# One-core vision tower: the first ffn layer's 192 inputs sliced 128 and 64 instead of 96 and 96

### What is the reference?

```python
h = h + attn(layernorm(h))            # 12 heads of 16, quantised weights and activations
xn = layernorm(h)
cls_tokens, patch_tokens = xn[:, :6], xn[:, 6:]
patch_out = gelu(patch_tokens @ moe0_W1 + moe0_b1) @ moe0_W2 + moe0_b2     # 192 -> 768 -> 192
# the 6 class tokens: pairs of 5 experts (192 -> 768 -> 192) and a gate
out = h + concatenate([cls_out, patch_out], axis=1)
```

### What was edited?

The normed tokens xn get 64 further columns, a copy of their last 64, so that their transposed second slice holds inputs 128 to 191 twice, on partitions 0 to 63 and 64 to 127. The weights of those 64 inputs are stored with even blocks of columns on the lower half and odd blocks on the upper. `hidden_pair(i)` multiplies 128 inputs of two blocks one after the other, then the 64 of each from its own half. The six calls of `hidden` become three of `hidden_pair`, at other places in the order. The class tokens, the experts' and the gate's weights take the same slices, with zeros set by GpSimd under the second.

```diff
-        mw1_sb = sb("mw1_sb", [96, KC, HID])
+        mw1_sb = sb("mw1_sb", [128, HID])
+        mw1_hi = sb("mw1_hi", [128, NF // 2, 128])
...
-        xn = sb("xn", [128, NC, C])
-        xnT = [sb(f"xnT{i}", [96, KC, N]) for i in range(2)]
+        xn = sb("xn", [128, NC, 256])
+        xnT = [sb(f"xnT{i}", [128, 2, N]) for i in range(2)]
...
-            sp.dma_start(mw1_sb[:, :, :], mw1).then_inc(s_fw, 16)
+            sp.dma_start(mw1_sb[0:96, :], mw1[:, 0, :]).then_inc(s_fw, 16)
+            sp.dma_start(mw1_sb[96:128, :], mw1[0:32, 1, :]).then_inc(s_fw, 16)
+            for odd in range(2):
+                sp.dma_start(mw1_hi[64 * odd:64 * (odd + 1), :, :],
+                             mw1[32:96, 1, :].rearrange("p (f s n) -> p s f n", s=2, n=128)[:, odd]).then_inc(s_fw, 16)
...
-                sp.dma_start(aw1_sb[:, :, :, :], aw1).then_inc(s_ew, 16)
+                sp.wait_ge(s_rest, 2)
+                to = aw1_sb[:, :, :].rearrange("p k (e n) -> p k e n", e=NEXP)
+                sp.dma_start(to[0:96, 0], aw1[:, :, 0, :]).then_inc(s_ew, 16)
+                sp.dma_start(to[96:128, 0], aw1[0:32, :, 1, :]).then_inc(s_ew, 16)
+                sp.dma_start(to[0:64, 1], aw1[32:96, :, 1, :]).then_inc(s_ew, 16)
...
+                if t == 0:
+                    pool.wait_ge(s_fps, Z_STEPS)
+                    pool.wait_ge(s_wt, 8)
+                    pool.memset(aw1_sb[:, 1, :], 0.0).then_inc(s_rest, 1)
+                    pool.memset(gw_sb[:, 1, :], 0.0).then_inc(s_rest, 1)
...
-                    nc.scalar.copy(xnT[par][:, :, :].rearrange("p k n -> p (k n)"), PS[0:96, 4, :]).then_inc(n_tc, 1)
+                    nc.scalar.copy(xnT[par][:, :, :].rearrange("p k n -> p (k n)"), PS[:, 4, :]).then_inc(n_tc, 1)
...
-                    last.then_inc(xn_done, 1)
+                    last.then_inc(xn_part, 1)
+                    wait(dve, xn_part, at(0))
+                    V.tensor_copy(xn[:, :, C:256], xn[:, :, 128:C]).then_inc(xn_done, 1)
...
-                def hidden(f):
+                def hidden_pair(i):
                     if ffn:
-                        if f < 2:
-                            wait(pe, n_tc, at(-1))
-                            if back:
-                                wait(pe, o_sbd, at(0))
-                            elif f == 1:
-                                wait(pe, gelud[NF - 1], at(-2))
-                        else:
-                            wait(pe, gelud[f - 2], at(-1))
-                        for k in range(KC):
-                            last = mm(PS[:, 4 + f % 2, NCLS:N], mw1_sb[:, k, 128 * f:128 * (f + 1)], xnT[par][:, k, NCLS:N],
-                                      k == 0, k == KC - 1)
-                        last.then_inc(f1[f], 1)
+                        for f in (2 * i, 2 * i + 1):
+                            if f < 2:
+                                wait(pe, n_tc, at(-1))
+                                if back:
+                                    wait(pe, o_sbd, at(0))
+                                elif f == 1:
+                                    wait(pe, gelud[NF - 1], at(-2))
+                            else:
+                                wait(pe, gelud[f - 2], at(-1))
+                            mm(PS[:, 4 + f % 2, NCLS:N], mw1_sb[:, 128 * f:128 * (f + 1)], xnT[par][:, 0, NCLS:N], True, False)
+                        for odd in range(2):
+                            f, half = 2 * i + odd, slice(64 * odd, 64 * (odd + 1))
+                            mm(PS[:, 4 + f % 2, NCLS:N], mw1_hi[half, i, :], xnT[par][half, 1, NCLS:N], False, True)\
+                                .then_inc(f1[f], 1)
...
                 ints_in()
-                hidden(0)
+                hidden_pair(0)
...
                 score(2)
-                hidden(1)
                 score(3)
-                hidden(2)
+                hidden_pair(1)
...
                 score(4)
-                hidden(3)
                 transpose_shift(0)
                 score(5)
-                hidden(4)
-                hidden(5)
+                hidden_pair(2)
```

More of the change, by code:

```diff
@@ L140, in vit_tower @@
         o_sb = sb("o_sb", [128, NC, C])
-        clsT = sb("clsT", [96, KC, NCLS, B])
-        aw1_sb = sb("aw1_sb", [96, NEXP, KC, HID])
+        clsT = sb("clsT", [128, 2, NCLS, B])
+        aw1_sb = sb("aw1_sb", [128, 2, NEXP * HID])
         ab1_sb = sb("ab1_sb", [128, NEXP, NF])
@@ L146, in vit_tower @@
         ab2_sb = sb("ab2_sb", [NEXP, C])
-        flat1 = aw1_sb[:, :, :, :].rearrange("p e k n -> p (e k n)")
+        flat1 = aw1_sb[0:96, :, :].rearrange("p k n -> p (k n)")
         flat2 = aw2_sb[:, :, :, :].rearrange("p e f n -> p (e f n)")
@@ L159, in vit_tower @@
         z2 = flat2[:, 2 * n_g + n_z:2 * n_g + n_z + B // 8 * C].rearrange("p (a n) -> p a n", n=C)
-        gw_sb = sb("gw_sb", [96, KC, 2 * NCLS])
+        gw_sb = sb("gw_sb", [128, 2, 2 * NCLS])
         sel = sb("sel", [NEXP, 2, NCLS, B])
@@ L230, in vit_tower @@
         n_pow, n_t, n_tc, hb_done, cls_done = sem("n_pow"), sem("n_t"), sem("n_tc"), sem("hb_done"), sem("cls_done")
+        xn_part, s_rest = sem("xn_part"), sem("s_rest")
         e_hcls, e_gate = sem("e_hcls"), sem("e_gate")
@@ L328, in expert_weights @@
                 sp.dma_start(ab2_sb[:, :], ab2).then_inc(s_ew, 16)
-                sp.dma_start(gw_sb[:, :, :], gw).then_inc(s_ew, 16)
+                sp.dma_start(gw_sb[0:96, 0, :], gw[:, 0, :]).then_inc(s_ew, 16)
+                sp.dma_start(gw_sb[96:128, 0, :], gw[0:32, 1, :]).then_inc(s_ew, 16)
+                sp.dma_start(gw_sb[0:64, 1, :], gw[32:96, 1, :]).then_inc(s_ew, 16)
             def slots(buf, side, which, of):
@@ L618, in _ @@
                 act.dma_start(zpair[:, :, e, :], z1[T1 * e:T1 * (e + 1), :, :]).then_inc(s_zall, 16)
-            act.wait_ge(s_fw, 48)
+            act.wait_ge(s_fw, 96)
             steps(act, body)
@@ L900, in body @@
                     for c in range(NC):
-                        last = V.scalar_tensor_tensor(xn[:, c, :], hr[:, c, :], mv_n[:, c, 0:1],
+                        last = V.scalar_tensor_tensor(xn[:, c, 0:C], hr[:, c, :], mv_n[:, c, 0:1],
                                                       sc_n[:, 1, c:c + 1].broadcast_to([128, C]), ALU.subtract, ALU.mult)
-                    last.then_inc(xn_done, 1)
+                    last.then_inc(xn_part, 1)
+                    wait(dve, xn_part, at(0))
+                    V.tensor_copy(xn[:, :, C:256], xn[:, :, 128:C]).then_inc(xn_done, 1)
                 if fa:
@@ L1041, in _ @@
             pe.wait_ge(s_wt, 8)
-            pe.wait_ge(s_fw, 48)
+            pe.wait_ge(s_fw, 96)
             tok = clsT[:, :, :, :].rearrange("p k i b -> p k (i b)")
@@ L1054, in first_layer @@
                         last = mm(PS[:, 2 * (a % 3) + f // 3, NCLS * B * (f % 3):NCLS * B * (f % 3 + 1)],
-                                  aw1_sb[:, a, k, 128 * f:128 * (f + 1)], tok[:, k, :], k == 0, k == KC - 1)
+                                  aw1_sb[:, k, HID * a + 128 * f:HID * a + 128 * (f + 1)], tok[:, k, :], k == 0, k == KC - 1)
                 last.then_inc(e_h, 1)
             def gates_and_first_expert():
-                pe.wait_ge(s_ew, 80)
+                pe.wait_ge(s_ew, 16 * 9)
+                pe.wait_ge(s_rest, 2)
                 pe.wait_ge(cls_done, B)
@@ L1132, in normed @@
                             wait(pe, oT_done[1], at(0))
-                        for k in range(KC):
+                        for k in range(2):
                             for c in range(NC):
-                                last = T.transpose(PS[0:96, 4, N * k + 128 * c:N * k + 128 * (c + 1)],
-                                                   xn[:, c, 96 * k:96 * (k + 1)], ident[:, :])
+                                last = T.transpose(PS[:, 4, N * k + 128 * c:N * k + 128 * (c + 1)],
+                                                   xn[:, c, 128 * k:128 * (k + 1)], ident[:, :])
                         last.then_inc(n_t, 1)
```

### What did one profiled run look like?

How to read it: one execution, slowest core, us unless ns; L and a number is a source line. 1 busy time by engine, 2 the same in 40 slices (tenths; PEclk the granted TensorE clock), 3 DMA queues, 4 the chain that set the end, 5 groups by cost and what they waited for, 6 DMA issues and landing times.

```text
span 530.4 us, 10301 instructions
## 1 busy us (share of the span) xinstructions
PE 440.2 (83%) x3372; PEld 344.1 (65%) x3372; DVE 339.2 (64%) x958; ACT 277.9 (52%) x498; POOL 195.5 (37%) x250
## 2 busy tenths in 40 slices
PE   1991155778939999999999999999999989879897
PEld 1990133344726868677686877777686767757796
DVE  6460235768717878787877878788777766743012
ACT  0330031445627676676777666676777667562212
POOL 6777225141504342525344242524344241211300
PEclk9997555786969999999999999999999999997799
DMA  7553014538952433325242432325152342000000
GB/s 172 126 145 87 8 44 113 114 91 189 297 130 64 100 76 77 89 61 121 56 104 67 97 84 65 89 64 130 45 112 67 92 89 74 5 16 0 16 20 7
DMA packets 25699, 45.14 MB, mean 85 GB/s; under 512 B 6466, under 2 KB 21624, under 8 KB 25448
## 3 DMA queue, kind: packets, MB, share of 16 engines
q1 hardware_dynamic: 23192, 41.94, 32.0%
q0 software_dynamic: 1424, 2.07, 1.8%
q10 hardware_dynamic: 1056, 0.79, 0.6%
HBM read 30.34 MB, written 12.58 MB: 81 GB/s over the span
## 4 chain that ended last, share of the span: by engine, by line
PE 60%; DVE 14%; POOL 9%; issue 7%; DMA 6%; ACT 2%; SPq 1%; POOLq 0%; DVEq 0%; ACTq 0%
PE PS L977 56%; DVE negmax L763 6%; POOL gath L424 6%; DMA parts<-room 4%; PE PS L1135 2%; DVE o L807 2%; DMA qk<-shiftT 1%; PE PS L1155 1%; POOL aw_sb L408 1%; SPq L336 1%; PE PS L1245 1%; DVE recip L805 1%; ACT probs L532 1%; DVE shift L775 1%; PE PS L1264 1%
## 5 line engine op out<-in xcount | busy, mean ns | idle before, releaser
L763 DVE TENSOR_REDUCE negmax<-PS 128x4 f32<-128x1024 f32 x96 | 116.8, 1219 | 51.2 <-PE PS L977 51.2
L977 PE MATMUL PS<-qk 96*128 96x256 bf16 (+1 forms) x768 | 120.9, 283 | 18.7 <-DMA qk<-shiftT 11.5
L532 ACT ACTIVATE probs<-PS 128x1024 f32<-128x1024 f32 x96 | 96.3, 1020 | 54.3 <-PE PS L977 54.2
L977 PE MATMUL PS<-xnT,mw_sb 96*128 96x250 f32 x384 | 100.7, 398 | 11.6 <-DVE o L807 11.0
L977 PEld LDWEIGHTS PS<-qk 96*128 96x128 bf16 (+1 forms) x768 | 71.8, 100 | 45.2 <-issue 19.1
L977 PEld LDWEIGHTS PS<-xnT,mw_sb 96*128 96x128 f32 x384 | 71.9, 203 | 21.5 <-issue 13.0
L516 ACT ACTIVATE hid<-PS,mb_sb 128x250 f32<-128x250 f32 x96 | 44.8, 466 | 59.2 <-PE PS L977 59.2
L977 PE MATMUL PS<-mw_sb,hid 128*128 128x192 f32 x384 | 74.6, 332 | 0.0
L977 PEld LDWEIGHTS PS<-mw_sb,hid 128*128 128x128 f32 x384 | 62.7, 191 | 6.8 <-issue 5.8
L977 PE MATMUL PS<-probs,vals 128*32 128x256 f32 x768 | 52.3, 390 | 0.8 <-ACT probs L532 0.7
L476 POOL TENSOR_TENSOR sc_n<-sc_n,neg_half 128x2 f32<-128x2 f32 x16 | 11.1, 692 | 88.4 <-DVE sc_n L889 88.4
(11 more groups left out here) (164 smaller groups left out, 672.8 us busy)
## 6 DMA issues: line engine op xcount, KB each, us to landing
qk<-parts SPq DMA_DIRECT2D x192, 96.0 KB, 3.0
parts<-room SPq DMA_DIRECT2D x48, 192.0 KB, 2.7
aw_sb<-in_aw SPq DMA_DIRECT2D x2, 2880.0 KB
out<-o_sb SPq DMA_DIRECT2D x16, 96.0 KB, 3.2
out<-o_sb SPq DMA_DIRECT2D x16, 91.5 KB
mw_sb<-in_mw SPq DMA_DIRECT2D x2, 576.0 KB
hid<-in_x SPq DMA_DIRECT2D x1, 768.0 KB, 6.8
zall<-aw_sb ACTq DMA_DIRECT2D x2, 384.0 KB
```

Source lines behind the costliest of these rows:

```text
L532: nc.scalar.activation(probs[:, u % 4, :, :, :].rearrange("p a c n -> p (a c n)"), PS[:, 2 * (u % 2):2 * (u % 2) + 2, :].rearrange("p a n ...
L763: V.tensor_reduce(negmax[:, 2 * u:2 * u + 2, :], PS[:, 2 * (u % 2):2 * (u % 2) + 2, :].rearrange("p a (c n) -> p a c n", c=NC), AX.X, ALU. ...
L977: return T.matmul(o_, l, r, start=first, stop=final)
```

### How fast was the old version?

| | us |
|---|---|
| median of 3 runs | 528.54 (528.52 to 532.82) |
| the profiled execution's own time | 532.11 |
| its span in the profile | 530.4 |
| PE busy | 440.2 (83%) |
| PEld (weight loads, beside PE) busy | 344.1 (65%) |
| DVE (VectorE) busy | 339.2 (64%) |
| ACT (ScalarE) busy | 277.9 (52%) |
| POOL (GpSimd) busy | 195.5 (37%) |
| chain that ended last | PE 60%, DVE 14%, POOL 9%, issue 7%, DMA 6% |

### What was expected?

The prediction took TensorE to bound the kernel almost everywhere, with VectorE bound too where the change acts. It summed 528.5 + 4.5 - 3.1 + 1.5 = 531.4 and predicted 531.5 us, between 525.5 and 538.

### Did it help?

The kernel now needs 3.3% more time.

The kernel after takes 547.48 us (545.54 to 551.13), 1.033 times the kernel before beside it (530.52 us), with a 95% interval of 1.025 to 1.041. That is slower, as forecast, but by 17 us where 3 were forecast, and outside the stated range.

What follows compares the result with a forecast made beforehand.

Steps and rivals of the forecast that it cites:

- The mechanism: Loop: second hidden block ahead of score(2) starts VectorE's third maximum 0.46 us later; its 9.4 us chain carries this to i_p.
- The term for the loop: Loop: the 0.46 us delay less the slack gives 0.35 us per image, over 13 images +4.5 us.
- slack: Loop: VectorE's chain of 9.4 us from third maximum to i_p's transposes can slip by about 0.1 us.
- The bound of 538 us: Slow end of the range: if the halves do not overlap, the delay doubles and the tail gains nothing, about 538 us.
- The saving that was to be moved: Hidden pairs: six slots instead of eight save 0.46 us per pair, 1.4 us per image of TensorE's work.
- The tail: Program's end: six fewer slots in the last hidden layer give back 2.1 us, the image before about 1; -3.1 in the sum.
- The start: Program's start: the memsets and the split loads cost +1.5 us.
- The other side: Loop: VectorE's chain has more give, half of 1.4 us comes through in 13 images; with tail about 518 us; faster 0.11.

Runs made afterwards that it cites:

- block-by-block run: The kernel after, but in the last step alone the six hidden blocks are multiplied one by one, each its 128 then its 64 inputs; 548.70 us, 1.038 times the kernel before.

### Why the prediction named the direction and missed the size

The kernel is 17 us slower, mainly because the new order of TensorE's work delays a chain on VectorE in every step: the kernel before with nothing but the new order took 541.75 us, 10.7 more than before. The rest, about 7 us by the medians, is the price of the 64-row products, and what the profiles show of it falls where the program ends: with these filled up to 128 rows by zeros, the changed kernel took 540.52 us, and from VectorE's last o (the attention's output, written once a step) to the end its profile shows 53.4 us instead of 58.1 (55.0 in the kernel before).

**The mechanism was right.** The forecast said that the second hidden block, now ahead of the third score, delays VectorE's third row maximum, and that VectorE's chain of 9.4 us carries this to i_p, the integers that TensorE transposes later in the step, so that time saved behind that score becomes a wait there. VectorE's wait grew from 1.93 to 2.69 us, the chain kept its length (9.34 us), and TensorE waited up to 0.4 us for i_p. With only the third score put ahead of the first pair the changed kernel took 538.00 us, 9.5 less. Still, slower was not what the forecast held likeliest: it gave 0.34 to that and 0.55 to a time within 1%.

**The term for the loop was mis-sized.** The forecast put six slots (a slot is the time of one record) of 0.23 us in the place of four, hence a delay of 0.46 us, less a slack of 0.1, and 13 images: +4.5 us. The delay was 0.76 us. In the steady loop a step grew from 23.69 to 24.35 us, and all 14 steps that have both scores and a hidden layer take part, 14 x 0.66 = 9.2 us; in the trace the lag grows from 1.6 us at the third o to 10.2 at the last. What failed is the step that priced the 64-row products at two slots. They ran together, as the forecast expected, but four records cost 0.62 us, nearly three slots, the four 128-row records ahead of them 1.01 us instead of 0.92, and the tokens' transposes behind them took 0.28 us to the next start instead of 0.22. The bound of 538 us stood for halves that do not overlap; they did overlap, and the time still lay above it. By the forecast's own terms (twice the delay, nothing back at the end, 1.5 us at the start) that case adds up to 539 to 541 us.

**The saving that was to be moved did not exist.** The forecast took 1.4 us a step from TensorE's work. The last pair of a step, with the work up to the next score, took 2.96 us with halves, 2.99 us with full products, and 2.99 us in the kernel before. Where the height of the product changes between 128 and 64 rows, the weights' load begins no earlier than the product, while in an unbroken row it runs ahead (by 0.21 us with the products filled up: load at 326.09, product at 326.30). With the same slices but the blocks one by one, 12 such changes a step, the kernel took 574.74 us. The Trainium skill, "TensorE: Matmul & The Clock Gate", section "The mechanism", says that matmuls on different rows of the array overlap, and lists that weight loads overlap a running product only if they go to other rows; the same section also lets a load run ahead into a background weight buffer. The trace agrees on the first (0.62 us for the pair of halves and for one alone). It does not agree with the list on the second, since in an unbroken row of 128-row products the loads ran beside the products (four records in 0.84 us), which the sentence on the background buffer would allow.

**The tail had the wrong sign.** For fewer slots in the last two hidden layers the forecast gave back 3.1 us at the end; behind the last o the changed kernel lost 3.2. In the last layer but one it did get 2.3 us back (8.49 us before, 6.21 after), but from the clock: the granted clock there was 0.50 at first before and 1.00 after, and 24 records at the 1.69 us for eight of the loop would take 5.1 us, an estimate that leaves out waits for the gelu, of which the 6.21 hold 1.1; so the pairs themselves saved nothing there. In the last layer it lost 5.0 us (11.4 us up to the second layer before, 16.4 after). Before, the clock rose from 0.50 to 1.00, from 1.2 to 2.4 GHz, within that layer; after, it stayed at 0.50 through the layer and the first expert's products behind it. With the blocks of this last layer multiplied singly, TensorE had no pause and the clock still stayed low; with the products filled up it rose in the layer, behind the same wait of 3.04 us for xn. In all seven kernels the clock was near 0.50 early in this layer: it rose within it in the three without 64-row products and in none of the four with them. With the blocks multiplied singly in every step it even fell to 0.50 within the layer before, TensorE being busy all the while. So at the program's end the low clock goes with the 64-row products, and not with the waits between the pairs; in the loop, where it was at 1.00, they did not bring it down. Why this is so no run shows.

**The start.** The forecast's +1.5 us for memsets and loads cannot be told from what the starts differ by anyway. At VectorE's third o the changed kernel was 1.6 us late; the kernel before with only the new order, which has none of these loads, was 1.9 us late, and a kernel that differs from the changed one in its last step alone was 1.3 us early.

**The other side.** The strongest case for a faster kernel, more give in VectorE's chain, would have needed work saved on TensorE. When the third score came first, VectorE's chain no longer set the step, and it was still 23.82 us (23.69 before): TensorE was busy as long as before, and what it saved in waiting for o went into a wait of 0.38 us a step for ScalarE's copy into h_all, which the order of the pairs brings. What the pairs would give without that wait no run shows.

### What carries over to other kernels?

Ahead of any reordering, look at which engine's long chain hangs on the next item in line: here 0.76 us put ahead of the score that starts a busy chain came back as 0.66 us in every step, whatever was saved behind it. Price half-height products with the way in and the way out: here each cost about 0.1 us and took back the 0.2 us that two halves side by side saved. Whether more of them in a row would pay no run shows. A trace of before can hint at such a price: here a score just ahead of the column-strip products took 0.54 us to the next start, 0.44 elsewhere. A product that computes less can also run the stretch at the lower clock, so read the clock's row behind it too.

### What did the runs show of the hardware that was not expected?

- Two records of a float32 product of 64 rows among products of 128 rows take 0.62 us from start to start, and so do four records in two halves; 128-row products in an unbroken row take 0.84 us for four, 0.42 for two.
- The granted clock stayed at 0.50 from 502 to 517 us in the kernel after, with TensorE busy for 13.9 of these 15 us, in a stretch of 128-row and 64-row products and the first expert's 128-row products behind them; in the kernels with 96-row or 128-row products alone it rose while that layer ran. In the block-by-block run it stayed low for at least 18 us, from 499 to 517, with TensorE busy in all of it.
